# VectorE's small pieces of a step stand between its scan and its addition, in a bidirectional Mamba and mixture-of-experts kernel

## The chip, the core and the metric

The kernel runs on one core of one Trainium2 chip. The core has four compute engines with instruction streams of their own: TensorE (PE in the profile, its weight loads PEld), VectorE (DVE), ScalarE (ACT) and GpSimd (POOL). SyncE (SP) issues DMAs. Each stream is worked off in the order in which it is written, and the streams meet at semaphores. The metric is the device time of one execution in microseconds (us), lower is better, as the median of the runs.

## The reference

The input is `x` of shape (4, 1024, 256). It is normalised once, and the result goes through two branches that are added to `x`.

```python
xn = layernorm(x)
# Mamba, forward and on the flipped sequence; E = 512, N = 16 states, 4 taps
xi, z = split(xn @ in_w)
xi = silu(causal_conv(xi) + conv_b)
dt, B, C = split(xi @ xproj_w)
delta = softplus(dt @ dt_w + dt_b)
h = exp(delta * A) * h + (delta * xi) * B      # over time, per channel and state
y = (sum over n of h[n] * C[n] + xi * Dp) * silu(z)
branch1 = y @ out_w                            # both directions summed
# experts: 8, top 2 per token, 1280 places each
branch2 = scatter(w3[e] @ (silu(g) * u)),  g, u = split(w12[e] @ layernorm(xn) rows of e)
out = x + branch1 + branch2
```

Everything is in float32.

## The kernel before, in words

After a prologue (norms, router, table of places, first tiles) the kernel runs 64 iterations of 16 steps each, 1024 steps. An iteration belongs to one batch row, one of four units (direction and half of the sequence, 512 tokens) and a quarter `q` of the 16 states. The 16 steps are 4 states (`n`) times 4 channel blocks (`e`) of 128 channels. Beside the scan, an iteration carries one tile of the next unit's prologue (convolution, `u`, `delta`), one tile of the last unit's epilogue (`z`, gating, output projection) and one group of 160 expert rows. `iteration(before, now, after)` is written for each engine; `due(step, s, ...)` says whether a piece stands in step `s` of this iteration (steps 0 to 15), of the one before (16 and up) or of the one after (negative). The tables `PE_AT`, `ACT_AT`, `DVE_AT` and `POOL_AT` hold these steps. The steps of VectorE's pieces are

```python
DVE_AT = dict(zlast=5, u2=2, delta=7, z=9, up=(9, 11, 13, 15))
```

In one step `s` the engines do this for the scan:

- ScalarE writes `exp(delta*A)` into one of two PSUM banks, `ps_a` (step 7 uses `ps_x`), line 1018. It needs the scan of step `s-2` done.
- GpSimd writes `bm`, the product with B, for two steps at a time, line 722. It has two buffers.
- VectorE runs `scan` (line 1686) over 512 tokens into `h`.
- TensorE, four steps later, transposes the state's four blocks into one of two banks `ps_hT` (`turn_states`, line 1357). I call the transposition of step `s` turn(k), with k = s-4, counted modulo 16. It waits for scan(k) to scan(k+3) where k is a multiple of four, and always for add(k-2), which has read the same bank.
- VectorE then adds the transposed state times C to `y` (`add_state`, line 1699): add(k), in step k+4.

VectorE's pieces are `make_u2` (line 1579, needs ScalarE's tanh, line 827), `delta` (line 1586, needs ScalarE's log, line 857), `silu_z` (line 1593, needs ScalarE's tanh of z, line 871), and four `times_up` (line 1613, each needs TensorE's product for `up`, line 1272, and ScalarE's tanh of the gate). In the last four iterations `silu_last` and `gate_last` stand in.

TensorE's pieces around them, in order within steps: step 3 the projection of `u` (line 1176), steps 4 and 5 `c_turn` (1193) and `v_in` (1187), step 7 `z_in` (line 1215, needs `delta` done), step 10 the first `up` product and `xi_in` (1147), step 11 gate and second `up`, step 12 turn(8) alone, step 13 turn(9), the transposition of the gated `y` (`yg_turn`, line 1235, needs GpSimd's `gate_y`, line 630), gate and third `up`, step 14 turn(10) and half of `out_proj` (line 1243), step 15 turn(11), its other half, the fourth `up` and half of the convolution (1166). All expert products of `gate` and `up` have line 1272, those of `down` line 1284.

Of the kernel before, what the change touches and what calls it, by code (L numbers as in the profile page):

```python
# [30 lines left out]
ET = E // P  # L31
# [17 lines left out]
NPI = NS // TT  # L49
# [35 lines left out]
def mixed_block(nc, x, ln_g, ln_b, routerT, w12T, w3T, mamba, const, out):  # L85

    ctx = ExitStack()
    with ctx:
# [188 lines left out]
        def run(eng, iteration):  # L277

            def around(b, uu, q):
                iteration(at(b, uu, q - 1), at(b, uu, q), at(b, uu, q + 1))

            def batch(b):
                for uu in range(UNITS):
                    if isinstance(b, int) and b == 0 and uu < 2:
                        for q in range(TT):
                            around(b, uu, q)  # L290
                    else:
                        around(b, uu, 0)
                        with eng.Fori(1, TT - 1) as q:
                            around(b, uu, q)
                        around(b, uu, TT - 1)

            iteration(None, None, at(0, 0, 0))
            batch(0)
            with eng.Fori(1, BATCH - 1) as b:
                batch(b)  # L300
            batch(BATCH - 1)
            iteration(at(BATCH - 1, UNITS - 1, TT - 1), None, None)
# [13 lines left out]
        def due(step, s, before, now, after):  # L316

            return (before, now, after)[1 - step // STEPS] if step % STEPS == s else None
# [12 lines left out]
        def pro_tt(uu, q):  # L331

            return order(DIR[uu % UNITS], q)
# [18 lines left out]
        def _(eng):  # L352
# [199 lines left out]
            def iteration(before, now, after):  # L552
                if now and not now.pro:
                    load_last(now.b, now.uu, now.q)
                if now:
                    b, uu, q, g, _, _ = now
                    end = isinstance(q, int) and q == TT - 1

                    if not end:
                        if before:  # L560
                            held(b_ready, g * (2 * NPI))
                        held(bbc_in, g * 16 + 16)
                        load_bbc(uu, q + 1, first_g(b, uu) + TT)
# [34 lines left out]
        def _(eng):  # L598
# [111 lines left out]
            def iteration(before, now, after):  # L710
                if now and isinstance(now.q, int) and now.q == 0:
                    held(du_done, 2 * now.g + 2 * TT)
                for j in range(2 * NPI):
                    if now:
                        b, uu, q, g, _, _ = now
                        n, half = j // 2, j % 2
                        if j == 0:
                            held(bbc_in, g * 16 + 16)

                        if j or not (isinstance(g, int) and g == 0):  # L720
                            held(scan_done, g * 16 + 2 * j)
                        eng.tensor_tensor(bm[j % 2][:], duT[uu % 2][:, 2 * half:2 * half + 2, :],  # L722
                                          bbc[:, bass.ds(q % 2, 1), n, :].broadcast_to([P, 2, H]),
                                          ALU.mult).then_inc(b_ready, 1)
# [715 lines left out]
        def _(eng):  # L1440
# [134 lines left out]
            def make_u2(ps):  # L1575
                eng.wait_ge(th_done, ps + 1)
                eng.wait_ge(yi_mm, ps)
                eng.wait_ge(du_done, 2 * ps)
                eng.scalar_tensor_tensor(out=u2[:], in0=th[:], scalar=1.0, in1=cv, op0=ALU.add,
                                         op1=ALU.mult).then_inc(u2_done, 1)  # L1580

            def delta(uu, q, ps):

                held(sp_step, ps * 3 + 3)
                tt = pro_tt(uu, q)
                eng.scalar_tensor_tensor(out=dT[uu % 2][:, :, bass.ds(tt * P, P)],
                                         in0=ps_q[:, :].rearrange("p (e t) -> p e t", e=ET), scalar=0.0,
                                         in1=sp[:], op0=ALU.max, op1=ALU.add).then_inc(d_done, 1)


            def silu_z(es):
                eng.wait_ge(tz_done, es + 1)
                eng.scalar_tensor_tensor(out=sz[:], in0=sz[:], scalar=1.0, in1=ps_q[:, :], op0=ALU.add,
                                         op1=ALU.mult).then_inc(sz_done, 1)


            def silu_last(q):
                eng.wait_ge(last_t, q + 1)
                part = dT[0][:, bass.ds(q, 1), :].rearrange("p a e -> p (a e)")
                eng.scalar_tensor_tensor(out=part, in0=part, scalar=1.0, in1=ps_q[:, :], op0=ALU.add,  # L1600
                                         op1=ALU.mult).then_inc(last_sz, 1)

            def gate_last(q):
                eng.wait_ge(last_sz, q + 1)
                eng.wait_ge(stt_done, ITERS * NS + STT0 - TT + q + 1)
                eng.tensor_tensor(end_sz[q], y[(UNITS - 1) % 2][:, epi_tt(UNITS - 1, q), :], end_sz[q],
                                  ALU.mult).then_inc(yg_done, 1)

            def times_up(g, i):

                eng.wait_ge(tg_done, g * 4 + (i + 1))
                eng.wait_ge(u_mm, g * 4 + (i + 1))
                eng.scalar_tensor_tensor(out=tu[i % 2][:], in0=tg[i % 2][:], scalar=1.0, in1=ps_m[1][:, 0:2 * CH],  # L1613
                                         op0=ALU.add, op1=ALU.mult).then_inc(tu_done, 1)
# [60 lines left out]
            def scan(it, n, e):  # L1675
                s = n * ET + e
                flip = slice(None) if DIR[it.uu] == 0 else slice(None, None, -1)
                eng.wait_ge(a_ready, it.g * 16 + (s + 1))
                if s % 2 == 0:
                    eng.wait_ge(b_ready, it.g * 8 + (s // 2 + 1))  # L1680
                if e == 0:
                    eng.wait_ge(ht_ready, it.g * 16 + 4 * n)
                    if n or not (isinstance(it.g, int) and it.g == 0):
                        eng.wait_ge(saved, it.g * 4 + (n - 1))
                init = state[:, bass.ds(it.q * NPI + n, 1), e] if it.uu % 2 == 1 else 0.0
                eng.tensor_tensor_scan(h[n % 2][:, e, flip], ex_of(s)[:, flip],  # L1686
                                       bm[s // 2 % 2][:, e % 2, flip], init, ALU.mult, ALU.add)\
                   .then_inc(scan_done, 1)

            def add_state(it, n, tt):  # L1690

                k = n * TT + tt
                par = it.uu % 2
                if k == 0 and isinstance(it.q, int) and it.q == 0:
                    eng.wait_ge(yi_done, it.g + TT)
                    held(c_done, it.g + TT)
                eng.wait_ge(ht_ready, it.g * 16 + (k + 1 + HT0))
                eng.wait_ge(stt_done, it.g * 16 + (k + 1))
                eng.scalar_tensor_tensor(out=y[par][:, tt, :], in0=ps_hT[tt % 2][:, :],  # L1699
                                         scalar=c_t[par][:, tt, bass.ds(it.q * NPI + n, 1)],  # L1700
                                         in1=y[par][:, tt, :], op0=ALU.mult, op1=ALU.add)\
                   .then_inc(stt_done, 1)

            def iteration(before, now, after):
                for s in range(STEPS):
                    if now:
                        scan(now, s // ET, s % ET)

                    it = before if s < ET else now
                    if it:  # L1710
                        add_state(it, (s // ET - 1) % NPI, s % ET)
                    near = [s, before, now, after]
                    it = due(DVE_AT["u2"], *near)
                    if it and it.pro:
                        make_u2(it.g + TT)
                    if before and not now and 1 <= s <= ET:
                        gate_last(s - 1)
                    it = due(DVE_AT["zlast"], *near)
                    if it and not it.pro:
                        silu_last(it.q)  # L1720
                    it = due(DVE_AT["z"], *near)
                    if it and it.epi:
                        silu_z(it.g - TT)
                    for i, step in enumerate(DVE_AT["up"]):
                        it = due(step, *near)
                        if it:
                            times_up(it.g, i)
                    it = due(DVE_AT["delta"], *near)
                    if it and it.pro:
                        delta((it.uu + 1) % UNITS, it.q, it.g + TT)  # L1730

            run(eng, iteration)


# [57 lines left out]
```

## Time and profile before

| | us |
|---|---|
| median of 3 runs | 2534.17 |
| lowest, highest | 2533.09, 2534.38 |
| the profiled execution | 2533.89 |
| its span | 2532.2 |
| TensorE matmuls busy | 2253.5 (89%) |
| TensorE weight loads busy | 2055.5 (81%) |
| VectorE busy | 2177.6 (86%) |
| GpSimd busy | 2060.5 (81%) |
| ScalarE busy | 1634.8 (65%) |

The span is that of the profiled execution, from its first instruction to its last; its own time is 1.7 us more. No engine is busy all the time, so it matters which engine waits for which, and where in an iteration. In a row of the timeline the number in square brackets is the time in which the engine stood idle just before the instruction, with the instruction that released it. Ends of matmuls are modelled, so a wait of some tenths on TensorE can be hidden under the end of the matmul before it; starts are more reliable.

### The profile page before, as it was taken

To read this page: it belongs to the slowest core of one execution; us is meant where nothing else is said; L and a number is where in the kernel's file an instruction comes from. 1 tells how busy PE (TensorE), PEld (TensorE's weight loads), DVE (VectorE), ACT (ScalarE), POOL (GpSimd) and SP (SyncE) were. 2 spreads that over 40 slices of the span, in tenths; PEclk is the share of its full clock that TensorE was granted. 3 is DMA by queue.
4 is the path that set the end of the run, shared out by engine and by line. 5 is a ranking of instruction groups with operands and counts; after the bars stand their busy time and mean duration, and the time that the engine had idled before them with its cause. 6 is when DMAs were issued, how large, how long until landed. Compare 5 with 4: busy or idle time off the path is not lost.

```text
span 2532.2 us, 58381 instructions
## 1 busy us (share of the span) xinstructions
PE 2253.5 (89%) x16144; PEld 2055.5 (81%) x16144; DVE 2177.6 (86%) x2862; ACT 1634.8 (65%) x3169; POOL 2060.5 (81%) x1672
## 2 busy tenths in 40 slices
PE   6659899999999999899898999989999999998887
PEld 5548888888888888888888888888888888898776
DVE  7339899988998998989988899888989889898896
ACT  6446666666666666666765666666666666666553
POOL 1757788888888888888888888888888888888886
PEclk7669999999999999999999999999999999999999
DMA  5551212222222221222212222222312222121221
GB/s 183 109 166 59 73 43 51 83 50 74 65 60 59 56 84 48 62 65 80 61 34 81 51 74 65 59 51 54 92 49 62 65 77 50 47 71 33 76 50 19
DMA packets 117362, 170.42 MB, mean 67 GB/s; under 512 B 29170, under 2 KB 104818, under 8 KB 108852
## 3 DMA queue, kind: packets, MB, share of 16 engines
q1 hardware_dynamic: 87412, 138.01, 16.7%
q0 software_dynamic: 29696, 29.45, 8.2%
q8 instruction: 108, 1.77, 0.3%
q14 instruction: 146, 1.20, 0.2%
HBM read 137.56 MB, written 34.03 MB: 68 GB/s over the span
## 4 chain that ended last, share of the span: by engine, by line
PE 66%; issue 14%; POOL 8%; DVE 5%; ACT 5%; DMA 1%; POOLq 0%; DVEq 0%; ACTq 0%; SPq 0%
PE ps_m L1272 16%; PE ps_hT L1357 14%; PE ps_m L1284 9%; PE ps_x L1166 6%; PE ps_q L1215 4%; POOL bm L722 4%; PE ps_q L1243 4%; DVE hy L1686 3%; PE ps_q L1187 3%; POOL sz L630 2%; PE ps_x L1147 2%; PE ps_q L1202 2%; PE ps_x L1176 2%; PE ps_q L1235 1%; DVE hy L1699 1%
## 5 line engine op out<-in xcount | busy, mean ns | idle before, releaser
L1699 DVE SCALAR_TENSOR_TENSOR hy<-ps_hT,c_t,hy 128x512 f32<-128x512 f32 x1024 | 748.4, 731 | 80.8 <-PE ps_hT L1357 74.4
L722 POOL TENSOR_TENSOR bm<-duT,big 128x1024 f32<-128x1024 f32 x256 | 646.2, 2525 | 42.6 <-DVE hy L1686 38.4
L722 POOL TENSOR_TENSOR bm<-big 128x1024 f32<-128x1024 f32 x256 | 649.6, 2537 | 31.1 <-DVE hy L1686 28.4
L1272 PE MATMUL ps_m<-xbT,wmoe 128*128 128x160 f32 x4096 | 636.8, 304 | 13.4 <-ACT gs L901 13.4
L1686 DVE TENSOR_TENSOR_SCAN hy<-ps_a,state,bm 128x512 f32<-128x512 f32 x480 | 611.9, 1275 | 38.8 <-ACT ps_a L1018 38.1
L1357 PE MATMUL ps_hT<-cst,hy 128*128 128x128 f32 x4096 | 622.4, 280 | 23.5 <-DVE hy L1699 10.0
L1686 DVE TENSOR_TENSOR_SCAN hy<-ps_a,bm 128x512 f32<-128x512 f32 x480 | 582.6, 1214 | 61.8 <-ACT ps_a L1018 36.7
L1272 PEld LDWEIGHTS ps_m<-xbT,wmoe 128*128 128x128 f32 x4096 | 590.4, 195 | 18.4 <-issue 14.1
L1357 PEld LDWEIGHTS ps_hT<-cst,hy 128*128 128x128 f32 x4096 | 489.2, 144 | 114.3 <-issue 68.0
L1018 ACT ACTIVATE ps_a<-big,negA 128x512 f32<-128x512 f32 x480 | 328.9, 690 | 150.1 <-DVE hy L1686 147.6
L1018 ACT ACTIVATE ps_a<-dT,negA 128x512 f32<-128x512 f32 x480 | 328.8, 690 | 126.0 <-DVE hy L1686 124.0
L693 POOL DMA_INDIRECT out<-ybr,to_row x128 | 190.5, 1488 | 234.4 <-issue 224.0
L1284 PE MATMUL ps_m<-hm,wmoe 128*128 128x160 f32 x2048 | 321.2, 300 | 0.0
L639 POOL TENSOR_TENSOR hm<-tg,gs 128x320 f32<-128x320 f32 x256 | 284.3, 1111 | 6.9 <-DVE tg L1613 2.1
L1284 PEld LDWEIGHTS ps_m<-hm,wmoe 128*128 128x128 f32 x2048 | 286.5, 191 | 0.0
L1215 PE MATMUL ps_q<-in_w,xnE 128*128 128x512 f32 x240 | 150.7, 761 | 116.7 <-issue 116.7
L1166 PE MATMUL ps_x<-xi,taps 128*128 128x128 f32 x1536 | 197.5, 280 | 8.6 <-ACT ps_x L820 8.6
L1166 PEld LDWEIGHTS ps_x<-xi,taps 128*128 128x128 f32 x1536 | 188.2, 197 | 9.7 <-ACT ps_x L820 9.7
L1215 PEld LDWEIGHTS ps_q<-in_w,xnE 128*128 128x128 f32 x240 | 46.4, 213 | 164.2 <-issue 164.2
L1613 DVE SCALAR_TENSOR_TENSOR tg<-tg,ps_m 128x320 f32<-128x320 f32 x256 | 123.5, 482 | 51.6 <-PE ps_m L1272 50.0
L683 POOL DMA_INDIRECT xbr<-xf_d,from_row x128 | 123.5, 965 | 45.5 <-issue 41.2
L900 ACT ACTIVATE tg<-ps_m 128x320 f32<-128x320 f32 x256 | 108.2, 423 | 80.4 <-POOL hm L639 79.4
(157 smaller groups left out, 2920.1 us busy)
## 6 DMA issues: line engine op xcount, KB each, us to landing
big<-bT_d SPq DMA_DIRECT2D x64, 1024.0 KB, 4.8
wmoe<-in_w12T SPq DMA_DIRECT2D x64, 256.0 KB, 3.5
wmoe<-in_w3T SPq DMA_DIRECT2D x64, 128.0 KB, 3.3
xnP<-xnT_d SPq DMA_DIRECT2D x64, 128.0 KB, 4.5
xnE<-xnT_d SPq DMA_DIRECT2D x60, 128.0 KB
out<-ygT POOLq DMA_DIRECT2D x60, 128.0 KB, 3.2
taps<-taps_d SPq DMA_DIRECT2D x8, 768.0 KB, 4.3
big<-in_x SPq DMA_DIRECT2D x8, 512.0 KB, 5.7
```

The lines of the kernel that those rows point to most:

```text
L639: eng.tensor_tensor(hm[:, 2 * i:2 * i + 2, :].rearrange("p f c -> p (f c)"), tu[i % 2][:], gs[i % 2][:], ALU.mult).then_inc(hm_done, 1)
L683: eng.indirect_dma_start(xbr[:, j, :], None, xf_d, bass.IndirectOffsetOnAxis(ap=from_row[:, j, 0:1], axis=0)).then_inc(xb_in, 16)
L693: eng.indirect_dma_start(out, bass.IndirectOffsetOnAxis(ap=to_row[:, j, 0:1], axis=0), ybr[:, j * D:(j + 1) * D], None, bounds_check=TOKEN ...
L722: eng.tensor_tensor(bm[j % 2][:], duT[uu % 2][:, 2 * half:2 * half + 2, :], bbc[:, bass.ds(q % 2, 1), n, :].broadcast_to([P, 2, H]), ALU.m ...
L1018: eng.activation(ex_of(s)[:, :], dT[uu % 2][:, e, :], ACT.Exp, scale=negA[DIR[uu]][:, bass.ds(q * NPI + n, 1), e]).then_inc(a_ready, 1)
L1166: ins = eng.matmul(ps_x[:, e * P:(e + 1) * P], taps[:, e * HALO + k, :], xi[:, e, off:off + P], start=False, stop=(k == HALO - 1), skip_gr ...
L1215: ins = eng.matmul(ps_q[:, :], xnE[:, k, :], in_w[d][:, k, E:2 * E], start=(k == 0), stop=(k == KD - 1))
L1272: ins = eng.matmul(ps_m[up][:, f * CH:(f + 1) * CH], w12[w][:, k, c0:c0 + P], xbT[:, k, :], start=(k == 0), stop=(k == KD - 1))
L1284: ins = eng.matmul(ps_m[0][:, k * CH:(k + 1) * CH], w3[w][:, f, k * P:(k + 1) * P], hm[:, f, :], start=(f == 0), stop=(f == FB - 1))
L1357: ins = eng.transpose(ps_hT[tt % 2][:, e * P:(e + 1) * P], h[n % 2][:, e, tt * P:(tt + 1) * P], ident)
L1686: eng.tensor_tensor_scan(h[n % 2][:, e, flip], ex_of(s)[:, flip], bm[s // 2 % 2][:, e % 2, flip], init, ALU.mult, ALU.add)\
L1699: eng.scalar_tensor_tensor(out=y[par][:, tt, :], in0=ps_hT[tt % 2][:, :], scalar=c_t[par][:, tt, bass.ds(it.q * NPI + n, 1)], in1=y[par][: ...
```

## The change

In `iteration` of VectorE the three lines that call `add_state` move from their place right behind the scan to the end of the step, behind the pieces. A step without a piece is as before.

```diff
                     if now:
                         scan(now, s // ET, s % ET)
 
-                    it = before if s < ET else now
-                    if it:
-                        add_state(it, (s // ET - 1) % NPI, s % ET)
                     near = [s, before, now, after]
                     it = due(DVE_AT["u2"], *near)
                     if it and it.pro:
                         make_u2(it.g + TT)
...
                     it = due(DVE_AT["delta"], *near)
                     if it and it.pro:
                         delta((it.uu + 1) % UNITS, it.q, it.g + TT)
+
+                    it = before if s < ET else now
+                    if it:
+                        add_state(it, (s // ET - 1) % NPI, s % ET)
```

VectorE's order in steps 11 to 13 of an iteration, before. L1686 is the scan, L1699 the addition (add(7), add(8), add(9)), L1613 the experts' product `times_up`.

```order
 L1686 SCALAR_TENSOR_TENSOR hy<-ps_a1,bm1 128x512
 L1699 SCALAR_TENSOR_TENSOR hy<-ps_hT1,c_t0,hy 128x512
 L1613 SCALAR_TENSOR_TENSOR tg1<-tg1,ps_m1 128x320
 L1686 SCALAR_TENSOR_TENSOR hy<-ps_a0,bm0 128x512
 L1699 SCALAR_TENSOR_TENSOR hy<-ps_hT0,c_t0,hy 128x512
 L1686 SCALAR_TENSOR_TENSOR hy<-ps_a1,bm0 128x512
 L1699 SCALAR_TENSOR_TENSOR hy<-ps_hT1,c_t0,hy 128x512
 L1613 SCALAR_TENSOR_TENSOR tg0<-tg0,ps_m1 128x320
```

The same steps after the change.

```order
 L1686 SCALAR_TENSOR_TENSOR hy<-ps_a1,bm1 128x512
 L1613 SCALAR_TENSOR_TENSOR tg1<-tg1,ps_m1 128x320
 L1699 SCALAR_TENSOR_TENSOR hy<-ps_hT1,c_t0,hy 128x512
 L1686 SCALAR_TENSOR_TENSOR hy<-ps_a0,bm0 128x512
 L1699 SCALAR_TENSOR_TENSOR hy<-ps_hT0,c_t0,hy 128x512
 L1686 SCALAR_TENSOR_TENSOR hy<-ps_a1,bm0 128x512
 L1613 SCALAR_TENSOR_TENSOR tg0<-tg0,ps_m1 128x320
 L1699 SCALAR_TENSOR_TENSOR hy<-ps_hT1,c_t0,hy 128x512
```

The additions of steps 11 and 13 have moved behind the product that shares their step. Step 12 has no piece and is unchanged.

VectorE's order in steps 7 to 9, before; L1586 is `delta`, L1593 `silu_z`.

```order
 L1686 SCALAR_TENSOR_TENSOR hy<-ps_x,bm1 128x512
 L1699 SCALAR_TENSOR_TENSOR hy<-ps_hT1,c_t0,hy 128x512
 L1586 SCALAR_TENSOR_TENSOR big<-ps_q,th 128x4x128
 L1686 SCALAR_TENSOR_TENSOR hy<-ps_a0,bm0 128x512
 L1699 SCALAR_TENSOR_TENSOR hy<-ps_hT0,c_t0,hy 128x512
 L1686 SCALAR_TENSOR_TENSOR hy<-ps_a1,bm0 128x512
 L1699 SCALAR_TENSOR_TENSOR hy<-ps_hT1,c_t0,hy 128x512
 L1593 SCALAR_TENSOR_TENSOR sz<-sz,ps_q 128x512
 L1613 SCALAR_TENSOR_TENSOR tg0<-tg0,ps_m1 128x320
```

The same steps after the change.

```order
 L1686 SCALAR_TENSOR_TENSOR hy<-ps_x,bm1 128x512
 L1586 SCALAR_TENSOR_TENSOR big<-ps_q,th 128x4x128
 L1699 SCALAR_TENSOR_TENSOR hy<-ps_hT1,c_t0,hy 128x512
 L1686 SCALAR_TENSOR_TENSOR hy<-ps_a0,bm0 128x512
 L1699 SCALAR_TENSOR_TENSOR hy<-ps_hT0,c_t0,hy 128x512
 L1686 SCALAR_TENSOR_TENSOR hy<-ps_a1,bm0 128x512
 L1593 SCALAR_TENSOR_TENSOR sz<-sz,ps_q 128x512
 L1613 SCALAR_TENSOR_TENSOR tg0<-tg0,ps_m1 128x320
 L1699 SCALAR_TENSOR_TENSOR hy<-ps_hT1,c_t0,hy 128x512
```

`delta` has moved ahead of add(3), and in step 9 add(5) has moved behind two pieces. No other engine's order changes.

## Rows read from the trace of the kernel before

**Rows 1.** The page: the chain that ended last, by engine.

```profile
PE 66%; issue 14%; POOL 8%; DVE 5%; ACT 5%; DMA 1%; POOLq 0%; DVEq 0%; ACTq 0%; SPq 0%
```

**Rows 2.** Waits of TensorE: for what, us in total, times, longest.

```profile
PE ps_q L1215 <- issue: 116.7, 56, 2.3
PE ps_q L1235 <- POOL sz L630: 38.4, 32, 1.9
...
PE ps_x L1176 <- DVE u L1579: 10.8, 8, 3.4
...
PE ps_hT L1357 <- DVE hy L1699: 10.0, 16, 0.9
```

**Rows 3.** Waits of VectorE.

```profile
DVE hy L1699 <- PE ps_hT L1357: 74.4, 101, 5.6
DVE tg L1613 <- PE ps_m L1272: 50.0, 100, 2.3
```

**Rows 4.** TensorE and VectorE around `delta`, one iteration: start, duration, instruction, idle.

```profile
1024.18 0.75 DVE L1699 SCALAR_TENSOR_TENSOR hy<-ps_hT,c_t,hy 128x512 f32<-128x512 f32 x1
1025.33 0.69 DVE L1586 SCALAR_TENSOR_TENSOR dT<-ps_q,th 128x512 f32<-128x512 f32 x1 [0.40 <-ACT th L857]
1027.45 1.28 DVE L1686 TENSOR_TENSOR_SCAN hy<-ps_a,state,bm 128x512 f32<-128x512 f32 x1 [1.43 <-ACT ps_a L1018]
...
1026.13 1.96 PE L1215 MATMUL ps_q<-in_w,xnE 128*128 128x512 f32 x4 [1.98 <-issue]
```

**Rows 5.** VectorE in steps 11 and 12 of an iteration without a wait at L1235.

```profile
1109.73 0.73 DVE L1699 SCALAR_TENSOR_TENSOR hy<-ps_hT,c_t,hy 128x512 f32<-128x512 f32 x1
1110.80 0.49 DVE L1613 SCALAR_TENSOR_TENSOR tg<-tg,ps_m 128x320 f32<-128x320 f32 x1 [0.35 <-PE ps_m L1272]
1111.21 1.22 DVE L1686 TENSOR_TENSOR_SCAN hy<-ps_a,bm 128x512 f32<-128x512 f32 x1
```

**Rows 6.** TensorE in steps 11 to 15 of the same iteration.

```profile
1108.35 2.34 PE L1272 MATMUL ps_m<-xbT,wmoe 128*128 128x160 f32 x16
1110.52 1.04 PE L1357 MATMUL ps_hT<-cst,hy 128*128 128x128 f32 x8
1111.40 0.60 PE L1235 MATMUL ps_q<-cst,sz 128*128 128x128 f32 x4
1111.83 2.34 PE L1272 MATMUL ps_m<-xbT,wmoe 128*128 128x160 f32 x16
```

**Rows 7.** The same steps on TensorE where L1235 waits, up to turn(11).

```profile
1035.80 1.04 PE L1357 MATMUL ps_hT<-cst,hy 128*128 128x128 f32 x8
1038.06 0.63 PE L1235 MATMUL ps_q<-cst,sz 128*128 128x128 f32 x4 [1.22 <-POOL sz L630]
...
1042.00 0.60 PE L1357 MATMUL ps_hT<-cst,hy 128*128 128x128 f32 x4
```

**Rows 8.** VectorE in that iteration: product of step 13 and what follows.

```profile
1036.08 0.49 DVE L1613 SCALAR_TENSOR_TENSOR tg<-tg,ps_m 128x320 f32<-128x320 f32 x1 [0.20 <-PE ps_m L1272]
...
1040.98 0.49 DVE L1613 SCALAR_TENSOR_TENSOR tg<-tg,ps_m 128x320 f32<-128x320 f32 x1 [0.74 <-PE ps_m L1272]
1041.38 1.28 DVE L1686 TENSOR_TENSOR_SCAN hy<-ps_a,state,bm 128x512 f32<-128x512 f32 x1
1042.58 0.72 DVE L1699 SCALAR_TENSOR_TENSOR hy<-ps_hT,c_t,hy 128x512 f32<-128x512 f32 x1
1043.22 1.27 DVE L1686 TENSOR_TENSOR_SCAN hy<-ps_a,state,bm 128x512 f32<-128x512 f32 x1
```

**Rows 9.** VectorE and TensorE in steps 2 to 4: `u` and turn(0).

```profile
1014.92 0.68 DVE L1579 SCALAR_TENSOR_TENSOR u<-th,ps_x 128x512 f32<-128x512 f32 x1
1015.51 1.27 DVE L1686 TENSOR_TENSOR_SCAN hy<-ps_a,state,bm 128x512 f32<-128x512 f32 x1
...
1050.56 0.75 DVE L1699 SCALAR_TENSOR_TENSOR hy<-ps_hT,c_t,hy 128x512 f32<-128x512 f32 x1 [0.35 <-PE ps_hT L1357]
...
1015.65 1.07 PE L1176 MATMUL ps_x<-u,xp_w 128*48 128x128 f32 x8
1016.92 0.65 PE L1357 MATMUL ps_hT<-cst,hy 128*128 128x128 f32 x4 [0.19 <-DVE hy L1686]
```

**Rows 10.** TensorE by line: xcount, busy us and mean ns, idle.

```profile
L1215 PE MATMUL ps_q<-in_w,xnE 128*128 128x512 f32 x240 | 150.7, 761 | 116.7 <-issue 116.7
```

**Rows 11.** `z_in` after its wait in the iteration of rows 5, and two stretches' clock (PEclk).

```profile
1099.15 3.49 PE L1215 MATMUL ps_q<-in_w,xnE 128*128 128x512 f32 x4 [2.18 <-issue]
...
1099.10:1102.60 3.50, 3.45 (x5) 1.35 (x6) 1.22 (x1) 2.89 (x7) 0.92 (x2) 0.55 0.00 0
1026.10:1028.10 2.00, 1.97 (x6) 0.99 (x7) 0.65 (x1) 1.99 (x5) 0.73 (x2) 1.00 0.00 0
```

## The prediction, written before the changed kernel was run

> **What bounds the kernel now.** I read the page's chain first. Two thirds of it is TensorE, VectorE has 5%, and 14% is "issue" [rows 1]. So a microsecond that VectorE loses or gains counts only where TensorE (or what feeds it) waits for it. The waits of TensorE come next. Two are large: `z_in` (L1215) stands idle 116.7 us at 56 of its 60 places, and the transposition of the gated y (L1235) 38.4 us at 32 of 60 [rows 2]; L1215 has 240 matmuls, four to a place, so 60 places [rows 10]. The first is put down to "issue", but the timeline shows `delta` on VectorE end at 1025.33 + 0.69 = 1026.02 and `z_in` begin at 1026.13 [rows 4]: it waits for `delta`, and `delta` itself waits for ScalarE's log. For the additions (L1699) TensorE waits only 10.0 us in all [rows 2]. Last I read the timeline of both engines in two iterations. They stand for two kinds: A, in which L1235 waits (28 times in the full iterations, and in the last four), and B, in which it doesn't (28 times). Kind B follows on a `z_in` that took 3.49 us in place of 1.96, at a granted clock of 0.55, that is near the lower level, 1.2 GHz, in place of 1.00 (2.4 GHz) [rows 4, 11]; TensorE is then late itself and finds GpSimd's result ready. In both kinds TensorE runs from L1235 to `v_in` with next to no idle time. So an iteration, some 36 to 37 us, is: `v_in`, log, `delta`, `z_in`, a dense stretch, L1235 (where A waits), a dense stretch, `v_in` again.
>
> **The change part by part.** No work is added or taken away. In each step with a piece the addition comes later by the piece, and the piece earlier by the 0.65 us that VectorE takes from one addition to the next instruction (1042.58 to 1043.22, [rows 8]). What a piece then waits for, the addition and the next scan wait for too.
>
> *The addition of step 11, which turn(9) needs.* TensorE's order here is second `up` product, turn(8), turn(9), L1235. Before, add(7) ran on VectorE while TensorE still made the product: in B it ended at 1109.73 + 0.73 = 1110.46, and the eight turns (x8) start at 1110.52, turn(9) half way, about 0.44 later, at 1110.96 [rows 5, 6]. Afterwards VectorE waits for the product (ready for it at 1110.80), begins add(7) 0.41 later (1111.21 is when the next instruction began), and it takes 0.73, to 1111.94. The nearest row for the way back to TensorE is `delta` to `z_in`, 0.11 us [rows 4]; so turn(9) begins at about 1112.02, taking 0.08. That is 1.06 us later than before. It is a round trip TensorE, VectorE, TensorE with only turn(8), 0.44 us, to cover it. In B nothing hides it: L1235 follows at once at 1111.40 and would move with it. With a tenth more further down (turn(11), next) B costs 1.1 us. In A the same arithmetic gives turn(9) at 1036.08 + 0.40 + 0.73 + 0.08 = 1037.29 and its end 0.44 later at 1037.73; L1235 begins at 1038.06 anyway, since it waits for GpSimd [rows 7, 8]. So A pays nothing here, as long as GpSimd's product isn't later; it needs `silu_z`, which comes earlier, and the first `up` product, which TensorE sets.
>
> *The addition of step 13, which turn(11) needs.* Between the third `up` product and turn(11) TensorE has turn(10) and half of `out_proj`, about 1.3 us. In A the product starts on VectorE at 1040.98, so add(9) ends at 1041.38 + 0.73 = 1042.11 and turn(11) can start at 1042.2, against 1042.00 [rows 7, 8]: 0.2 us.
>
> *The additions of steps 9, 15 and 7.* Behind the first `up` product TensorE has `xi_in`, some 1.8 us, and behind the fourth the convolution taps; add(5) and add(11) come in time. `delta` starts when the log is done, 0.40 us after the old add(3) would have let it [rows 4]; it can't start earlier by the change, so `z_in`'s wait stays. Add(3) then fills part of the 1.43 us in which VectorE waits for the exponential of step 8, and that scan starts when it did. Nothing is gained or lost, and VectorE's lag of this iteration is wiped out here. Without this cover add(3) would cost its 0.65 us in every iteration, up to 39 us.
>
> *The scans.* From step 9 on every scan comes up to 0.65 us later: where VectorE used to do its addition while TensorE made the product, it now waits first and adds afterwards. More than one addition it can't lose against a fixed TensorE, since from then on it arrives later and waits less. This lag lasts to step 8 of the next iteration. `u` (step 2) therefore starts when it did: 0.65 later by the lag, 0.65 earlier by the swap. Scan(3) is behind add(14) and comes 0.65 later; where that addition used to wait for its transposition, 0.35 us at 1050.56, `u` now covers this and 0.30 is left [rows 9]. turn(0) starts right on scan(3) (0.19 us of wait at 1016.92 [rows 9]), so TensorE loses 0.3 to 0.65 us before `v_in`; I take 0.3, since the additions there wait at most of the places of kind A. It doesn't add to a delay that TensorE already has: B stays at 1.1, and A costs the larger of 0.2 and 0.3. The nearest bounds for the whole of A are 0 (all hidden) and 0.65.
>
> *Sum.* B: 28 x 1.1 = 31 us. A: 28 x 0.3 = 8 us. The first four iterations have no epilogue and the last four no prologue, so that their slack differs; bounds 0 and 1.1 each, I take 0.3, 2 us. Together 41 us on the profiled execution's 2533.9 (span 2532.2 and 1.7 around it), which lies 0.3 below the median of the runs: 2575 us, 1.6% slower. The bounds of this sum: with B at 0.6, were the 0.41 and the latency smaller, and A at nothing, 2551; with all 60 at 1.1, 2600.
>
> **The rivals.**
>
> *R1: VectorE is the bound, and the pieces now cover its waits (faster).* It is 86% busy, and it waits 74.4 us at 101 additions [rows 3]. What could be covered is only what stands in a step with a piece: mostly step 2, about 34 places of 0.35 us [rows 9], 12 us. If `u` were also earlier, TensorE's 10.8 us at the projection could go [rows 2]. That makes 2534 - 23 = 2511. It decides if turn(9) doesn't wait longer than it saves, that is under 0.4 us. Against it: `delta` and `z_in` are tied to ScalarE, and the chain has 5% of VectorE. The Trainium skill, "Perfetto Trace Analysis", section "Identifying the Most-Contended Engine", ranks engines by occupancy, TensorE by its weight loads and not its matmuls; here VectorE (86%) would lead the weight loads (81%). By that rule this rival would be the forecast; the trace's chain puts VectorE at 5%, and I follow the chain.
>
> *R2: The delay in B is absorbed.* In A GpSimd and ScalarE set L1235, so they may be close behind in B too, or the delay may turn B's into A's; then only A's part and a few tenths stay, some 8 + 28 x 0.3 = 16 us: 2550. For it: iterations of both kinds have nearly the same length. Against it: in B L1235 shows no wait, so a later turn(9) moves it at once, and the stretch to `v_in` is dense.
>
> *R3: The new gap lowers TensorE's clock.* After a 2.18 us wait one `z_in` ran at 0.55 and lost 1.5 us, after 1.98 us another did not [rows 4, 11]. If the new gap of about 1 us brought that on in each B once more, 28 x 1.5 = 42 us come on top: 2617. The Trainium skill, "TensorE: Matmul & The Clock Gate", section "HAM oscillation — how this bites in real kernels", says that repeated idle gaps put the array's clock to half over and over. Against it: in A a gap of 1.22 us at nearly the same place leaves the turns and products at the same durations (0.63 and 0.60 for four turns) [rows 6, 7].
>
> *R4: Nothing moves.* The waits only change places: 2534. It needs turn(9) to have more slack than 0.5 us; it has 1110.96 - 1110.46.
>
> **How the numbers follow.** The forecast has 0.58 (2575, its own range 2556 to 2598), R2 0.13, R3 0.10, R1 0.11, R4 0.08. A measurement of this kernel can tell about 0.2% (5 us) from no change. Faster has R1: 0.11. Within 0.2% has R4: 0.08. Slower the rest: 0.81. The range, 2545 to 2602, takes in the forecast with both bounds and R2, and leaves out R1, R4 and most of R3.
>
> **What would show it.** Right: the wait "L1357 for DVE L1699" grows from 10 us to some 30 or more (in A it stands ahead of a shorter wait at L1235), L1235's wait for GpSimd shrinks, VectorE's waits at L1613 grow from 50 us by up to 0.65 at each of 100 to 200 places, its waits at the additions and at scan 8 shrink, `z_in`'s wait stays at 110 to 120 us, and the busy times of all engines stay. Wrong: if `delta` starts earlier and `z_in`'s wait falls, if turn(9) still follows turn(8) at once, or if L1235's wait stays and the turns' grows by much less than 30 us. If L1215's mean of 761 ns [rows 10] rises or falls by much, the clock has changed the mix of A and B and moved the time by another way than mine.

## The result, and the profile after

The changed kernel takes 2587.26 us (2586.38 to 2589.59, 4 runs), beside 2533.63 us of the kernel before on the same chip (4 runs). The ratio is 1.0209, 95% interval 1.0197 to 1.0221: 2.1% slower, 53.6 us. The forecast was 2575 us, 41 us slower, with a range of 2545 to 2602. The profiled execution took 2589.59 us, 55.7 us more than that of before (2533.89).

First the page of the changed kernel: the busy times, and the chain that ended last.

```profile
PE 2270.5 (88%) x16144; PEld 2034.7 (79%) x16144; DVE 2178.2 (84%) x2862; ACT 1639.8 (63%) x3169; POOL 2060.0 (80%) x1672
...
PE 60%; issue 14%; POOL 10%; DVE 10%; ACT 3%; DMA 1%; DVEq 1%; POOLq 0%; ACTq 0%; SPq 0%
```

VectorE is as busy as before to 0.6 us, so none of the 54 us is its own work. TensorE shows 17.0 us more of busy time (2253.5 before) for the same 16144 matmuls; part of that is how groups are drawn, as eight turns in one group take 1.04 us [rows 6] and the two groups of four below 0.65 and 0.66. VectorE's share of the chain has doubled from 5% [rows 1] to 10%. Next, the waits of TensorE in the changed kernel: what waits for what, us in total, times, longest.

```profile
PE ps_q L1215 <- issue: 116.3, 56, 2.3
PE ps_hT L1357 <- DVE hy L1699: 62.7, 86, 1.3
PE ps_hT L1357 <- DVE hy L1686: 25.0, 63, 0.9
...
PE ps_q L1235 <- POOL sz L630: 7.1, 13, 1.6
```

Against [rows 2] the transpositions' wait for additions rose from 10.0 to 62.7 us, GpSimd's product at L1235 is waited for 7.1 us in place of 38.4, and `z_in` waits what it did, 116.3 in place of 116.7. New is the second line of L1357: 25.0 us at 63 places for a scan. It was 7.5 before at 20 places, and it is the part that the forecast made too small. VectorE's waits in the changed kernel:

```profile
DVE tg L1613 <- PE ps_m L1272: 93.1, 157, 4.1
...
DVE hy L1699 <- PE ps_hT L1357: 42.1, 44, 4.6
...
DVE u L1579 <- ACT th L827: 31.2, 52, 3.2
```

The products of the experts are waited for longer, 93.1 us in place of 50.0, the transposed states shorter, 42.1 in place of 74.4 [rows 3]: VectorE's waits have changed places, as expected. The last line is again one that the forecast hadn't: `u` waits for ScalarE's tanh at 52 places; before, it did at four, 7.8 us in all.

This is the new wait at turn(9), first TensorE and then VectorE in the same steps of the changed kernel.

```profile
1124.43 2.34 PE L1272 MATMUL ps_m<-xbT,wmoe 128*128 128x160 f32 x16
1126.85 0.65 PE L1357 MATMUL ps_hT<-cst,hy 128*128 128x128 f32 x4
1128.09 0.66 PE L1357 MATMUL ps_hT<-cst,hy 128*128 128x128 f32 x4 [0.58 <-DVE hy L1699]
1128.76 0.63 PE L1235 MATMUL ps_q<-cst,sz 128*128 128x128 f32 x4
...
1126.88 0.49 DVE L1613 SCALAR_TENSOR_TENSOR tg<-tg,ps_m 128x320 f32<-128x320 f32 x1 [0.17 <-PE ps_m L1272]
1127.29 0.74 DVE L1699 SCALAR_TENSOR_TENSOR hy<-ps_hT,c_t,hy 128x512 f32<-128x512 f32 x1
```

In [rows 6] the eight turns were one unbroken group. Now turn(8) begins, VectorE meanwhile does its product and the addition, which ends at 1127.29 + 0.74 = 1128.03, and turn(9) begins at 1128.09. The distance from the product on VectorE to turn(9) is 1.21 us here, and 1.22 in the forecast (1110.80 to 1112.02).

The `z_in` of this iteration took 1.96 us, so it is one of those in which GpSimd's result used to be waited for. The late turn(9) costs it nothing: from `z_in` (1116.93) to L1235 (1128.76) it takes 11.83 us. Where `z_in` ran slow, L1235 follows on the late turn(9) at once, and the distance is 13.35 us (1078.24 to 1091.59):

```profile
1078.24 3.29 PE L1215 MATMUL ps_q<-in_w,xnE 128*128 128x512 f32 x4 [1.98 <-issue]
...
1091.09 0.66 PE L1357 MATMUL ps_hT<-cst,hy 128*128 128x128 f32 x4 [0.77 <-DVE hy L1699]
1091.59 0.60 PE L1235 MATMUL ps_q<-cst,sz 128*128 128x128 f32 x4
```

Before, such an iteration took 12.25 us (1099.15 [rows 11] to 1111.40 [rows 6]).

And this is the new wait at turn(0), VectorE first.

```profile
1142.11 0.69 DVE L1579 SCALAR_TENSOR_TENSOR u<-th,ps_x 128x512 f32<-128x512 f32 x1 [0.67 <-ACT th L827]
1142.72 0.74 DVE L1699 SCALAR_TENSOR_TENSOR hy<-ps_hT,c_t,hy 128x512 f32<-128x512 f32 x1
1143.38 1.21 DVE L1686 TENSOR_TENSOR_SCAN hy<-ps_a,bm 128x512 f32<-128x512 f32 x1
...
1143.20 1.07 PE L1176 MATMUL ps_x<-u,xp_w 128*48 128x128 f32 x8
1144.72 0.65 PE L1357 MATMUL ps_hT<-cst,hy 128*128 128x128 f32 x4 [0.45 <-DVE hy L1686]
```

`u` stands idle for the tanh, then the addition comes between `u` and scan(3), and turn(0) waits 0.45 us for that scan after the projection. In [rows 9] scan(3) followed `u` at once.

To see what each place costs I cut the iterations at four starts on TensorE's timeline: `z_in`, L1235, the projection of `u` (L1176) and `v_in` (L1187). The means are over the 52 to 54 full iterations in which all four starts have a record and no long stop lies; "slow" are those with a `z_in` of more than 2.1 us.

| kernel | slow `z_in` of 60 | `z_in` to L1235, slow | same, others | L1235 to projection | projection to `v_in` | `v_in` to `z_in` | iteration |
|---|---|---|---|---|---|---|---|
| before | 30 | 12.32 | 11.92 | 14.19 | 4.63 | 5.79 | 36.73 |
| changed | 18 | 13.33 | 11.94 | 14.44 | 4.96 | 5.78 | 37.57 |

Three stretches have grown. The first has by 1.01 us, where `z_in` ran slow, and not at all elsewhere. The second by 0.25 and the third by 0.33 in every iteration. The difference of the iteration, 0.84 us, times 60 is 50 of the 54 us; the rest isn't accounted for here.

### The profile page after: what moved, and what is told of

Same layout as the page of the kernel before. It is cut to its first block, busy times and chain, and to the rows that moved or that the text cites. A ratio compares the mean times of both kernels' runs of the same rounds, so it can differ in the third digit from the quotient of the medians.

```text
span 2587.9 us, 58381 instructions
## 1 busy us (share of the span) xinstructions
PE 2270.5 (88%) x16144; PEld 2034.7 (79%) x16144; DVE 2178.2 (84%) x2862; ACT 1639.8 (63%) x3169; POOL 2060.0 (80%) x1672
## 4 chain that ended last, share of the span: by engine, by line
PE 60%; issue 14%; POOL 10%; DVE 10%; ACT 3%; DMA 1%; DVEq 1%; POOLq 0%; ACTq 0%; SPq 0%
PE ps_m L1272 18%; PE ps_hT L1357 13%; PE ps_m L1284 7%; DVE hy L1686 6%; POOL bm L722 6%; PE ps_q L1215 5%; PE ps_x L1166 4%; DVE hy L1699 3%; PE ps_x L1147 3%; PE ps_q L1243 2%; PE ps_q L1187 2%; POOL table_d L662 2%; ACT ps_a L1018 1%; PE ps_q L1202 1%; PE ps_q L1235 1%
## 5 line engine op out<-in xcount | busy, mean ns | idle before, releaser
L1699 DVE SCALAR_TENSOR_TENSOR hy<-ps_hT,c_t,hy 128x512 f32<-128x512 f32 x1024 | 751.6, 734 | 45.5 <-PE ps_hT L1357 42.1
L1357 PE MATMUL ps_hT<-cst,hy 128*128 128x128 f32 x4096 | 635.1, 281 | 94.4 <-DVE hy L1699 62.7
L722 POOL TENSOR_TENSOR bm<-big 128x1024 f32<-128x1024 f32 x256 | 643.1, 2512 | 40.1 <-DVE hy L1686 35.1
L1357 PEld LDWEIGHTS ps_hT<-cst,hy 128*128 128x128 f32 x4096 | 473.3, 143 | 221.5 <-DVE hy L1699 107.4
L1272 PE MATMUL ps_m<-xbT,wmoe 128*128 128x160 f32 x4096 | 627.0, 302 | 12.4 <-ACT gs L901 12.3
L1686 DVE TENSOR_TENSOR_SCAN hy<-ps_a,state,bm 128x512 f32<-128x512 f32 x480 | 611.3, 1273 | 19.9 <-ACT ps_a L1018 19.2
L1686 DVE TENSOR_TENSOR_SCAN hy<-ps_a,bm 128x512 f32<-128x512 f32 x480 | 581.4, 1212 | 41.3 <-ACT ps_a L1018 19.4
L1272 PEld LDWEIGHTS ps_m<-xbT,wmoe 128*128 128x128 f32 x4096 | 580.2, 192 | 16.5 <-issue 13.4
L1018 ACT ACTIVATE ps_a<-big,negA 128x512 f32<-128x512 f32 x480 | 329.3, 690 | 158.7 <-DVE hy L1686 156.0
L1018 ACT ACTIVATE ps_a<-dT,negA 128x512 f32<-128x512 f32 x480 | 329.1, 690 | 135.7 <-DVE hy L1686 133.0
L639 POOL TENSOR_TENSOR hm<-tg,gs 128x320 f32<-128x320 f32 x256 | 277.8, 1085 | 9.6 <-DVE tg L1613 2.4
L1215 PE MATMUL ps_q<-in_w,xnE 128*128 128x512 f32 x240 | 143.7, 730 | 116.3 <-issue 116.3
L1613 DVE SCALAR_TENSOR_TENSOR tg<-tg,ps_m 128x320 f32<-128x320 f32 x256 | 123.0, 480 | 109.4 <-PE ps_m L1272 93.1
L1215 PEld LDWEIGHTS ps_q<-in_w,xnE 128*128 128x128 f32 x240 | 46.8, 216 | 164.5 <-issue 164.5
```

The lines of the kernel that those rows point to most:

```text
L639: eng.tensor_tensor(hm[:, 2 * i:2 * i + 2, :].rearrange("p f c -> p (f c)"), tu[i % 2][:], gs[i % 2][:], ALU.mult).then_inc(hm_done, 1)
L1018: eng.activation(ex_of(s)[:, :], dT[uu % 2][:, e, :], ACT.Exp, scale=negA[DIR[uu]][:, bass.ds(q * NPI + n, 1), e]).then_inc(a_ready, 1)
L1215: ins = eng.matmul(ps_q[:, :], xnE[:, k, :], in_w[d][:, k, E:2 * E], start=(k == 0), stop=(k == KD - 1))
L1272: ins = eng.matmul(ps_m[up][:, f * CH:(f + 1) * CH], w12[w][:, k, c0:c0 + P], xbT[:, k, :], start=(k == 0), stop=(k == KD - 1))
L1357: ins = eng.transpose(ps_hT[tt % 2][:, e * P:(e + 1) * P], h[n % 2][:, e, tt * P:(tt + 1) * P], ident)
```

## The experiments

All kernels compute the whole reference. Medians and ratios are against the kernel before on the same chip. A difference in us is that of the two medians; the ratio is estimated from the single runs and differs from it by up to 0.15%. Most kernels leave some additions behind their pieces and the others right behind the scan, by a set of steps. This is the edit against the changed kernel:

```diff
+                    if s not in LATE:
+                        it = before if s < ET else now
+                        if it:
+                            add_state(it, (s // ET - 1) % NPI, s % ET)
                     near = [s, before, now, after]
...
                         delta((it.uu + 1) % UNITS, it.q, it.g + TT)
 
-                    it = before if s < ET else now
-                    if it:
-                        add_state(it, (s // ET - 1) % NPI, s % ET)
+                    if s in LATE:
+                        it = before if s < ET else now
+                        if it:
+                            add_state(it, (s // ET - 1) % NPI, s % ET)
```

`LATE = ()` is the kernel before, `(2, 7, 9, 11, 13, 15)` the changed one. In the kernels with this set every line behind the tables is one higher than in the two kernels, so the scan is L1687, the addition L1700, the transposition L1358, `z_in` L1216 and the transposition of y L1236.

### Each swap by itself

```diff
+LATE = (11,)
```

> Only the addition of step 11 stands behind its piece, all others as before. Theory L (a lag): turn(9) starts 1.0 us late in the iterations whose z_in ran slow (28 to 30 of 60), hidden behind GpSimd's wait in the others, and VectorE's scans from step 12 on are up to 0.65 us late, so that turn(0) costs 0.33 us in every iteration: +30 and +20, some 2570 to 2585. Rival S (each swap pays only at its own place, and the loss at turn(0) comes from the swap of step 2): +18 to +30, 2552 to 2564, and no idle time at turn(0).

2578.93 us, ratio 1.0170 (1.0153 to 1.0187): +45 us. TensorE's waits:

```profile
PE ps_hT L1358 <- DVE hy L1700: 61.8, 79, 1.2
PE ps_q L1236 <- POOL sz L631: 7.2, 9, 1.6
PE ps_hT L1358 <- DVE hy L1687: 5.1, 9, 1.0
```

The wait for additions is that of the changed kernel, and the new wait for scans isn't there: 5.1 us in place of 7.5 before, and projection to `v_in` 4.59 us. So the lag that the forecast spoke of doesn't reach step 3. The time lies in the range of theory L, but by another sum: `z_in` to L1235 takes 13.34 us in the iterations with a slow `z_in`, 1.02 more, and there were 38 of them. By the mean over all iterations this stretch grew from 12.13 to 12.95 us, and 0.82 us times 60 is 49 us.

```diff
+LATE = (13,)
```

> Only the addition of step 13 stands behind its piece. Theory L: turn(11) 0.25 us late in every iteration and turn(0) 0.33 us late where VectorE really had to wait at the product of step 13 (about half of the iterations): +15 and +10 to +20, 2555 to 2568. Rival S: turn(11) alone, +15, 2549. In both turn(9) has no wait.

2548.23 us, ratio 1.0057 (1.0041 to 1.0074): +15 us. L1235 to projection takes 14.43 us in place of 14.19 in all iterations, projection to `v_in` 4.60. That is rival S.

```diff
+LATE = (2,)
```

> Only the addition of step 2 stands behind u. Theory L: there is no lag when step 2 begins, so u starts up to 0.65 us earlier, scan(3) when it did, and turn(0) isn't late: 2520 to 2536. Rival S: the swap itself makes scan(3) late against the projection of u: turn(0) +0.33 us in each iteration, 2553.

2553.31 us, ratio 1.0072 (1.0055 to 1.0089): +20 us, rival S again, to the figure. Projection to `v_in` is 4.96, the other stretches are as before. TensorE's wait for a scan is 25.4 us, VectorE's at `u` 37.9:

```profile
PE ps_hT L1358 <- DVE hy L1687: 25.4, 62, 0.9
...
DVE u L1580 <- ACT th L828: 37.9, 52, 3.3
```

The rows around one `u`: ScalarE's tanh, then VectorE.

```profile
1315.70 0.60 ACT L828 ACTIVATE th<-ps_x 128x512 f32<-128x512 f32 x1 [0.74 <-PE ps_x L1167]
...
1316.52 0.69 DVE L1580 SCALAR_TENSOR_TENSOR u<-th,ps_x 128x512 f32<-128x512 f32 x1
1317.12 0.74 DVE L1700 SCALAR_TENSOR_TENSOR hy<-ps_hT,c_t,hy 128x512 f32<-128x512 f32 x1
1317.79 1.27 DVE L1687 TENSOR_TENSOR_SCAN hy<-ps_a,state,bm 128x512 f32<-128x512 f32 x1
```

From the end of the tanh (1316.30) to scan(3) it takes 1.49 us. Before, in the iterations of the same kind, the tanh ended at 1014.26 and scan(3) began at 1015.51 [rows 9], 1.25; and where the addition waits, the tanh ended at 1050.89 and scan(3) began at 1051.82, 0.93 us.

```profile
1013.66 0.60 ACT L827 ACTIVATE th<-ps_x 128x512 f32<-128x512 f32 x1 [0.74 <-PE ps_x L1166]
1050.29 0.60 ACT L827 ACTIVATE th<-ps_x 128x512 f32<-128x512 f32 x1 [0.74 <-PE ps_x L1166]
...
1014.28 0.72 DVE L1699 SCALAR_TENSOR_TENSOR hy<-ps_hT,c_t,hy 128x512 f32<-128x512 f32 x1
...
1051.82 1.22 DVE L1686 TENSOR_TENSOR_SCAN hy<-ps_a,bm 128x512 f32<-128x512 f32 x1
```

In the other order 0.22 us pass between the end of the tanh and `u` (1316.30 to 1316.52), and the addition comes after that. Before, the addition began at the tanh's end (1014.28) and covered that handover, or it began 0.33 us ahead of the tanh's end (1050.56 [rows 9]) and covered more. Behind `u` the whole addition stands on the way from the tanh to turn(0).

```diff
+LATE = (9,)
```

> Only the addition of step 9 stands behind its two pieces. Theory L: no transposition waits for add(5), but the scans of steps 10 and on are 0.65 us late up to step 7 of the next iteration: turn(0) +0.33 us in every iteration and turn(9) some tenths in the slow ones, 2553 to 2562. Rival S: nothing waits for add(5), 2533 to 2537.

2548.06 us, ratio 1.0054 (1.0041 to 1.0067): +14 us, between the two expectations. No new wait at turn(0) (projection to `v_in` 4.62), against theory L. But `z_in` to L1235 is 12.58 in the slow iterations, 0.26 more, and there were 34 of them: turn(9), which needs add(7), starts 12.06 us behind `z_in` there, before 11.78. I read this as a lag: nothing was seen to wait for add(5) itself, yet add(7), two steps on, is late with it. It lasts long enough to reach turn(9), and not to turn(0) in the next iteration.

```diff
+LATE = (7, 15)
```

> Only the additions of steps 7 and 15 stand behind their pieces. Theory of round trips: add(3) lies in VectorE's wait for the exponential of step 8 and add(11) is covered by the convolution taps: 2530 to 2540, no new wait at a transposition. Rival (a lag of VectorE by itself costs): 2548 to 2555, as with step 9 alone.

2536.64 us, ratio 1.0013 (1.0002 to 1.0024), and an iteration takes 36.72 us, as before (36.73). Moving the additions behind `delta` and behind the fourth product costs next to nothing, as the forecast had it.

### Do the delays add, or does the larger cover the smaller?

```diff
+LATE = (2, 13)
```

> The additions of steps 2 and 13 stand behind their pieces, the others as before. The one alone cost 0.33 us an iteration before v_in (+20), the other 0.24 us before the projection (+15). Theory of serial round trips: they follow one another on TensorE and add, 0.57 us an iteration, 2562 to 2572, with both stretches of TensorE long. Rival (the larger covers the smaller, as in the prediction): 2550 to 2557.

2569.22 us, ratio 1.0149 (1.0132 to 1.0166): +36 us, where the parts were +15 and +20. Both stretches are long at once: L1235 to projection 14.43, projection to `v_in` 4.96. They add. This is the step of the prediction that failed.

That holds for delays at different places of TensorE's order. At one and the same place the larger covers the smaller: L1235 begins 12.58 us behind a slow `z_in` with the swap of step 9, 13.34 with that of step 11, and 13.33 with all six. The costs of the swaps taken one by one, 45 (step 11), 20 (step 2), 15 (step 13), 14 (step 9) and 2 to 3 us (steps 7 and 15), make some 97 us; the changed kernel costs 54. Step 9 is covered, and the rest is for the most part the number of slow `z_in`, 38 with step 11 alone and 18 with all six: the stretch from `z_in` to L1235 costs 49 us there and, by the same means (12.13 to 12.40), 16 here. Why there are fewer with all six is open.

### Work between the round trip's ends

Here TensorE makes the `up` product ahead of the gate product, so that the latter, 1.1 us, lies between the `up` product and the turns.

```diff
-                    for up, name in enumerate(("gate", "up")):
+                    for up, name in ((1, "up"), (0, "gate")):
```

With `LATE = ()`:

> The kernel before with the same exchange on TensorE, additions right behind the scans. Theory of round trips: no transposition waits for a product here, so nothing is gained by it; VectorE's waits at the products (42 us in steps 11 and 13) shrink, off the path: 2525 to 2540. Rival (VectorE's waits at the products are on the path): 2495 to 2515.

2530.77 us, ratio 0.9980 (0.9969 to 0.9991). VectorE's wait at the products falls from 50.0 [rows 3] to 24.6 us, and the kernel gains 3 us: nearly all of that wait was off the path.

```profile
DVE tg L1614 <- PE ps_m L1273: 24.6, 44, 2.2
```

With all six additions late:

> The changed kernel, in which TensorE makes the up product ahead of the gate product of the same step (steps 11 and 13), so that the gate product, 1.1 us, lies between the up product and the turns. Theory of round trips (an addition behind its piece makes TensorE wait for product, piece and addition, unless work of its own lies between): the waits at turn(9) and turn(11) go, 13 and more us each, the one at turn(0), 0.33 us an iteration, stays: 2550 to 2562. Rival (VectorE is simply later everywhere and TensorE follows): 2580 to 2590.

2587.16 us, ratio 1.0220 (1.0202 to 1.0238), as slow as the changed kernel. It misses the 2550 to 2562 of the theory of round trips and lies in the range of its rival, by which VectorE is simply later everywhere. The stretches tell how much of each is true. L1235 to projection is back at 14.19: turn(11) is covered. But turn(9) still waits:

```profile
1168.20 0.65 PE L1358 MATMUL ps_hT<-cst,hy 128*128 128x128 f32 x4
1169.16 0.66 PE L1358 MATMUL ps_hT<-cst,hy 128*128 128x128 f32 x4 [0.32 <-DVE hy L1700]
...
1167.98 0.46 DVE L1614 SCALAR_TENSOR_TENSOR tg<-tg,ps_m 128x320 f32<-128x320 f32 x1
1168.36 0.74 DVE L1700 SCALAR_TENSOR_TENSOR hy<-ps_hT,c_t,hy 128x512 f32<-128x512 f32 x1
```

The product on VectorE has no idle time before it here: it isn't waiting for TensorE but comes late, as I read it from step 9, where an addition now stands behind two pieces; by itself the swap of step 9 lengthened this stretch by 0.26 us, and that of step 2 left it as before. `z_in` to L1235 is 12.98 us in the slow iterations, between 12.32 and 13.33. And there were 37 slow `z_in`, the mean matmul there 857 ns in place of 730 in the changed kernel:

```profile
L1216 PE MATMUL ps_q<-in_w,xnE 128*128 128x512 f32 x240 | 172.0, 857 | 117.3 <-issue 117.3
```

Both kinds of iteration are shorter than in the changed kernel (37.89 us against 38.49, and 36.93 against 37.12), but more of them are of the slow kind, and the means are the same, 37.57. With the additions of steps 2 and 9 right behind their scans this is told apart:

```diff
+LATE = (7, 11, 13, 15)
```

> TensorE makes the up product first, and the additions of steps 7, 11, 13 and 15 stand behind their pieces, those of 2 and 9 right behind the scans. Theory: the gate product covers the round trips of 11 and 13, and there is no lag from step 9, so that turn(9) and turn(11) have no wait: 2530 to 2540. Rival (what kept turn(9) waiting in the fully changed kernel with the up product first is the swap of step 11 itself): turn(9) still 0.3 us idle and 2545 to 2560.

2534.05 us, ratio 0.9998 (0.9985 to 1.0010). All stretches are those of the kernel before (12.36 and 11.96, 14.20, 4.60, 5.77), and the wait for additions is nearly what it was:

```profile
PE ps_hT L1358 <- DVE hy L1700: 13.0, 20, 1.3
```

So the swap of step 11, worth 45 us by itself, and that of step 13, worth 15, cost next to nothing once TensorE has work of its own between its product and the turns and VectorE comes in time from step 9. Against the kernel with the same exchange and no late addition (0.9980) it is 4 to 5 us, and steps 7 and 15 alone cost 2 to 3.

### The wait of `z_in`

Two kernels leave VectorE as it was and move TensorE's `z_in`, behind turn(4) or two steps on.

```diff
-PE_AT = dict(zlast=3, xi=-6, conv=(-1, 1), proj=3, v=5, c=4, y=17, z=7, turn=13, out=(14, 15), slots=2,
+PE_AT = dict(zlast=3, xi=-6, conv=(-1, 1), proj=3, v=5, c=4, y=17, z=9, turn=13, out=(14, 15), slots=2,
```

> The kernel before with TensorE's z_in in step 9 in place of step 7, behind turn(4), one gate product and turn(5), which then lie in the 2 us in which it waits for delta. If that wait sets the time: 116 us less idle, part of it given back at L1235, which GpSimd sets in half of the iterations: 2480 to 2520. If GpSimd's chain to L1235 sets the time in both kinds of iteration: 2525 to 2536, with L1235's wait grown from 38 to over 100 us.

2625.72 us, ratio 1.0376 (1.0354 to 1.0397), worse than either expectation. The gate product that now stands ahead of `z_in` waits for ScalarE, whose tanh and copy of the first gate come behind its two table loads (1.28 us each), and VectorE waits for the tanh of a late z:

```profile
PE ps_m L1273 <- ACT gs L902: 182.8, 65, 3.3
...
DVE sz L1594 <- ACT sz L872: 138.0, 60, 3.4
```

I had counted the gate product as work that is ready.

With `z=8` only the four transpositions of turn(4) go ahead:

> The kernel before with TensorE's z_in behind turn(4) in place of ahead of it, so that four transpositions lie in its wait for delta. If TensorE's order sets L1235 where z_in ran slow and GpSimd sets it elsewhere: up to 0.4 us less in the slow iterations, 2518 to 2532. Rival (z_in's wait is on the path everywhere): 0.44 us in each of 56, 2505 to 2512.

2528.92 us, ratio 0.9984 (0.9974 to 0.9994).

```profile
PE ps_q L1236 <- POOL sz L631: 89.8, 59, 3.1
PE ps_q L1216 <- issue: 71.6, 56, 1.6
...
L1216 PE MATMUL ps_q<-in_w,xnE 128*128 128x512 f32 x240 | 117.9, 614 | 71.6 <-issue 71.6
```

`z_in` waits 45 us less, and its 240 matmuls take 614 ns each in place of 761: only one of 60 `z_in` is slow now. Yet the kernel gains 4 us. What was saved stands as a wait at L1235, which GpSimd now sets in 59 of 60 iterations, 89.8 us in place of 38.4. `z_in` to L1235 takes 11.98 us now, which is near the 11.92 of the iterations without a slow `z_in` before. I take GpSimd's chain from `v_in` on to be the floor below both kinds of iteration; that would explain why kinds A and B were so nearly equal in length before. No run here makes that chain shorter.

With the `up` product first as well:

> As the last, with the up product ahead of the gate product. The exchange alone gave 3 us; if the two add, 2515 to 2528, else as the last.

2527.84 us, ratio 0.9979 (0.9969 to 0.9988), 0.2% faster than the kernel before and the best of those that I ran, though it can't be told from `z=8` alone. So whether the two gains add isn't shown.

## Why the prediction was right or wrong

- **What bounds the kernel: right.** TensorE's order with its waits sets the time. VectorE's work was unchanged and 54 us came from what TensorE waits for.
- **turn(9): right in mechanism and size.** 1.06 us was expected, 1.01 measured in the iterations with a slow `z_in`, and nothing in the others, where L1235 waited for GpSimd anyway. The number of the former was wrong: 28 were counted, 18 there were. With 1.01 for 18 in place of 28 this term is smaller than forecast, and a slow `z_in` that is gone saves what it used to cost, 0.4 us; by the mean over all iterations (12.13 to 12.40 us) it is 0.27 x 60 = 16 us in place of 28 x 1.06 = 30.
- **turn(11): 0.2 us expected in kind A and a tenth in B, 0.25 measured in all.** Right in mechanism.
- **turn(0): the size was near, the reason wrong.** 0.3 us was taken for A, and 0.33 measured in every iteration. The forecast derived it from a lag of 0.65 us that would run from step 9 to step 8 of the next iteration. The kernels with the swap in 9, 11 or 13 alone have no new wait at turn(0) and a third stretch of 4.59 to 4.62 us, so no lag gets that far. The swap in step 2 alone gives all of it. The addition used to run in the time of ScalarE's tanh, or in the 0.22 us between the tanh's end and `u`, and now stands between `u` and scan(3). The sentence "`u` therefore starts when it did" has to be: `u` waits for the tanh.
- **"It doesn't add to a delay that TensorE already has: B stays at 1.1, and A costs the larger of 0.2 and 0.3": wrong.** This step failed, and it made its part of the sum 24 us short. The delays come one after another on TensorE. If TensorE is late at turn(11), it is also late at the convolution, so that the tanh, `u`, the addition and scan(3) are late behind it and not hidden beside it. The swaps of 2 and 13 together cost 36 us, 15 and 20 apart. So A cost 0.25 + 0.33 = 0.58 us, not 0.3, and so did B beside its 1.01: 0.58 x 60 = 35 us in place of 11 (28 x 0.3 in A and a tenth in each B). 16 + 35 = 51 us, where 41 was forecast. The sum came out only 13 us below the measured 54 by luck: the term of turn(9) was 14 us too large, by the number of slow iterations. With the 38 slow `z_in` of the kernel with step 11 alone the same mechanism would give 49 + 35 = 84 us, an estimate from the stretches of that kernel and of this one.
- **Steps 7, 9 and 15.** `delta`'s wait and `z_in`'s stayed (116.3 us), and 7 and 15 together cost nothing that matters: right. Step 9 was put down as free and costs 14 us by itself, through add(7), which follows it two steps later; the forecast had the lag and held it harmless there.
- **The rivals.** R1 (VectorE is the bound) is out: its waits at the additions fell by 32 us and the kernel became slower. The Trainium skill, "Perfetto Trace Analysis", section "Identifying the Most-Contended Engine", would have begun with VectorE's occupancy, the highest here with 86%. The trace's chain gave VectorE 5% and foretold this change better; no run here takes work from VectorE, so what that would bring isn't shown. And its waits only moved: at the additions they fell, at the products and `u` they rose, and its idle time in all grew from 354.6 to 409.7 us. R2 and R4 are out by the time. R3 (the new gap lowers the clock) didn't happen: the group of 16 products behind L1235 takes 2.34 us in the 52 iterations of the table, as before, and the mean clock rose from 0.952 to 0.961. The clock moved the time the other way, by the number of slow `z_in`.
- **The signs to look for.** TensorE's busy time was to stay and rose by 17.0 us. The others came as written, for L1357, L1235, L1613, the additions, scan 8 (VectorE's wait for the exponential, L1018, fell from 74.7 to 38.6 us) and `z_in`. The mean of L1215, named as the sign that the mix of kinds had changed, fell from 761 to 730 ns, and it had.

## What to carry to other kernels

When an operation is moved behind another on an in-order engine, look at who waits for the moved one, and ask whether that engine has also just made what the other needs: then a full round trip between the two engines appears, and its price is the trip less the work that lies between its ends (1.01 us at turn(9), and none once a gate product lay between and VectorE came in time). Two such trips at different places of TensorE's order added up here (15 and 20 us apart, 36 together), and two that end at the same transposition didn't. A saving is worth little below the next chain: 45 us less wait at `z_in` gave 4. So before filling a wait, find what will set the end of the stretch when it is gone.

## What the runs showed of the hardware

The four matmuls of `z_in` follow a wait of about 2 us and ran either in 1.96 us (granted clock 1.00, the level of 2.4 GHz) or in 2.4 to 3.65 us (0.55 for the 3.49 us of [rows 11], near the level of 1.2 GHz). The lost time doesn't go by that duration: before the change L1235 began 12.22 to 12.25 us behind `z_in` in 26 of the 30 slow iterations, whose `z_in` took 2.39 to 3.65 us. How often a `z_in` is slow differed between kernels that have the same wait there: 18 of 60 in the changed kernel, 38 with the swap of step 11 alone, 37 with the `up` product first and all additions late, 24 to 34 in the others. The mean iteration is 37.57 us in all of the first three, so it doesn't go by that length. The order looks regular: with step 11 alone mostly three or four slow `z_in` follow one another and then one at full speed, in the changed kernel one slow `z_in` and then mostly two or more at full speed. Before the change a slow one cost 0.4 us, since GpSimd's chain hid the rest; in the changed kernel 1.4 us. With four transpositions put into the wait, which was then 1.3 us long in the mean (71.6 us at 56 places), one of 60 was slow. The Trainium skill, "TensorE: Matmul & The Clock Gate", section "HAM oscillation — how this bites in real kernels", tells that idle gaps in a loop bring the clock down again and again; that much the same gap does so in a third of the iterations in one order and in two thirds in another, the runs show, but what picks the iterations is open. No run here was made to settle it.
